# Four-bit rounding in a language-model tower: shift by a multiple of each value's power of two instead of counted thresholds

**Profiler page.** One profiled execution on the slowest core, in us unless ns is written; L12 is line 12 of the kernel. 1 busy time (PEld: TensorE's weight loads), 2 busy tenths in 40 slices (PEclk: granted clock), 3 DMA queues, 4 the chain that ended last, 5 costly groups with the idle time before them and its releaser, 6 DMA issues. The chain is left out here.

```text
span 3232.8 us, 46406 instructions
## 1 busy us (share of the span) xinstructions
PE 2394.2 (74%) x15308; PEld 1758.1 (54%) x15309; DVE 1831.9 (57%) x4330; ACT 925.8 (29%) x2174; POOL 486.3 (15%) x437
## 2 busy tenths in 40 slices
PE   4972882899994996546666187966768866799996
PEld 2752441788883564235555174644446654577764
DVE  4872443455553111479999836889957755222225
ACT  2750220455541111132222021111138731122221
POOL 5534003121122001100000012000010004300015
PEclk9995996899995998865555577978879967899999
DMA  5003112433227001010000001000026655221224
GB/s 174 2 26 113 54 55 76 152 95 90 79 79 243 26 28 35 19 62 10 10 10 4 12 4 57 1 0 0 0 95 236 235 199 196 96 63 62 63 72 123
DMA packets 225566, 238.79 MB, mean 74 GB/s; under 512 B 18684, under 2 KB 203261, under 8 KB 223357
## 3 DMA queue, kind: packets, MB, share of 16 engines
q1 hardware_dynamic: 213890, 205.26, 19.5%
q0 software_dynamic: 11520, 31.47, 3.1%
HBM read 132.25 MB, written 102.33 MB: 73 GB/s over the span
## 5 line engine op out<-in xcount | busy, mean ns | idle before, releaser
L1275 PE MATMUL f_up_ps<-f_up_w,f_xT 128*128 (+1 forms) x1228 | 462.6, 515 | 1.6 <-ACT f_xT L1181 1.6
L1291 PE MATMUL f_y_ps<-f_down_w,f_hT 128*128 (+3 forms) x1190 | 295.1, 388 | 15.9 <-DVE f_hT L1434 15.9
L1432 DVE TENSOR_SCALAR f_hT<-f_hT_ps 128x256 f32<-128x256 f32 (+1 forms) x196 | 93.2, 486 | 374.2 <-PE f_hT_ps L1281 374.2
L1275 PEld LDWEIGHTS f_up_ps<-f_up_w,f_xT 128*128 128x128 f32 x1228 | 222.8, 194 | 138.8 <-issue 69.0
L1291 PEld LDWEIGHTS f_y_ps<-f_down_w,f_hT 128*128 128x128 f32 (+1 forms) x1190 | 213.4, 191 | 50.2 <-DVE f_hT L1434 12.8
L1162 POOL DMA_INDIRECT f_yg<-slot_outputs,f_slot x112 | 107.6, 961 | 823.0 <-DMA slot_outputs<-f_y 767.6
L1749 PE MATMUL dn_scores<-dn_qT,dn_kT 32*128 32x128 f32 x512 | 121.2, 407 | 139.2 <-DVE dn_upper L1788 80.2
L1423 DVE TENSOR_TENSOR f_hid<-f_gate,f_up_ps 128x352 f32<-128x352 f32 x111 | 57.6, 519 | 243.4 <-ACT f_gate L1195 243.2
L1749 PEld LDWEIGHTS dn_scores<-dn_qT,dn_kT 32*128 32x128 f32 x512 | 103.9, 297 | 157.5 <-DVE dn_upper L1788 74.5
L778 DVE SCALAR_TENSOR_TENSOR a_prob<-a_ring,a_e 128x512 f32<-128x512 f32 x128 | 80.9, 684 | 182.5 <-PE a_ring L570 142.6
L1780 ACT ACTIVATE dn_decay<-dn_decays,dn_neg_G 128x128 f32<-128x128 f32 x256 | 73.2, 368 | 315.5 <-PE dn_decays L1759 315.5
(11 more groups left out here) (360 smaller groups left out, 5082.0 us busy)
## 6 DMA issues: line engine op xcount, KB each, us to landing
a_e<-a_skew SPq DMA_DIRECT2D x32, 1024.0 KB, 5.8
a_skew<-a_g SPq DMA_DIRECT2D x16, 2048.0 KB, 7.6
f_xTr<-slot_rows SPq DMA_DIRECT2D x141, 128.0 KB, 2.0
slot_outputs<-f_y SPq DMA_DIRECT2D x141, 128.0 KB, 1.7
a_skew<-a_g SPq DMA_DIRECT2D x16, 1024.0 KB, 4.7
f_up_w<-in_f_w SPq DMA_DIRECT2D x18, 704.0 KB, 11.2
slot_rows<-zeros SPq DMA_DIRECT2D x1, 10112.0 KB, 28.8
f_up_w<-in_f_w SPq DMA_DIRECT2D x8, 1024.0 KB, 14.3
```

Source lines behind the costliest of these rows:

```text
L1275: mm = pe.matmul(out, xT[:, c, :], up_w[:, e, c, lo:hi], start=c == 0 and not biased, stop=c == DC - 1)
L1291: mm = pe.matmul(psY[:, 0:D], hT[0:m, j, :], down_w[0:m, e, j, :], start=j == 0 and not biased, stop=j == NI - 1)
L1432: i_ = dve.tensor_scalar(hT[:, lo:hi, :], psH[:, c, 0:hi - lo, :], 1.0, None, ALU.mult)
```

**Starting point.**

- median time: 3243.76 us (3242.21 to 3244.52)
- profiled execution: time 3234.88 us, span 3232.8 us
- TensorE matmul busy: 2394.2 us (74%)
- VectorE busy: 1831.9 us (57%)
- ScalarE busy: 925.8 us (29%)
- GpSimd busy: 486.3 us (15%)
- mean granted clock of TensorE: 0.831 of full speed
- weights rounded: from about 2001 to 2082 us of the span
- turns of the four-bit stage: from about 2121 to 2375 us of the span

**Computes.**

```python
_GRID = jnp.array([0.0, 0.5, 1.0, 1.5, 2.0, 3.0, 4.0, 6.0])
_MID = jnp.array([0.25, 0.75, 1.25, 1.75, 2.5, 3.5, 5.0])

def fp4_quant_dequant(x):
    xb = x.reshape(shape[:-1] + (shape[-1] // BLOCK, BLOCK))
    scale = jnp.max(jnp.abs(xb), axis=-1, keepdims=True) / 6.0
    scale = jnp.maximum(scale, jnp.float32(1e-12))
    xn = xb / scale
    idx = jnp.searchsorted(_MID, jnp.abs(xn))
    q = _GRID[idx] * jnp.sign(xn) * scale
    return q.reshape(shape)

def fp4_linear(x, w):
    return jnp.einsum('bsk,nk->bsn', fp4_quant_dequant(x), fp4_quant_dequant(w))

gate = fp4_linear(x, w_gate)          # 256 -> 704
y = fp4_linear(x, w_up)               # 256 -> 704
h = jax.nn.silu(gate) * y
return fp4_linear(h, w_down)          # 704 -> 256
```

**Modification.** One rounding had 14 instructions on VectorE; it has 10. Before, seven comparisons counted the thresholds that the scaled magnitude lay above, one instruction added the two counts, and one put the sign bit back. After, the block's inverse scale is multiplied by just under one (a small instruction), the signed value is scaled, its exponent bits are masked out, these are raised to at least 1.0 and multiplied by 1.5 x 2^22, and this number is added and subtracted again, which leaves the value rounded to the grid. The magnitude serves the block's maximum only, and its tile is then used for the shift. One of three tiles is gone. The weights, the inputs and the hidden row all go through this code; what calls it stands unchanged, but for the number of steps in the counts of the semaphore.

```diff
-MIDS_HALF = (0.25, 0.75, 1.25, 1.75)
-MIDS_ONE = (2.5, 3.5)
-MID_TWO = 5.0
 FP4_BLOCK = 16
...
+    STEPS = 10
+    STEP_SHIFT = 1.5 * 2.0 ** 22
...
-        self.mag = sb(f"{name}_mag", [P, width])
-        self.half, self.one = sb(f"{name}_half", [P, width]), sb(f"{name}_one", [P, width])
+        self.mag, self.quot = sb(f"{name}_mag", [P, width]), sb(f"{name}_quot", [P, width])
...
-    STEPS = 4 + len(MIDS_HALF) + 1 + len(MIDS_ONE) + 3
...
         if n == 2:
             return dve.reciprocal(self.inv[:, :], self.scale[:, :])
         if n == 3:
-            return dve.tensor_tensor(blocks(mag), blocks(mag), self.inv[:, :].unsqueeze(2).to_broadcast(wide), ALU.mult)
-        if n == first_half:
-            return dve.tensor_scalar(half, mag, MIDS_HALF[0], None, ALU.is_gt)
-        if n < first_one:
-            return dve.scalar_tensor_tensor(out=half, in0=mag, scalar=MIDS_HALF[n - first_half], in1=half, op0=ALU.is_gt, op1=ALU.add)
-        if n == first_one:
-            return dve.tensor_scalar(one, mag, MID_TWO, 2.0, ALU.is_gt, ALU.mult)
-        if n < last_one:
-            return dve.scalar_tensor_tensor(out=one, in0=mag, scalar=MIDS_ONE[n - first_one - 1], in1=one, op0=ALU.is_gt, op1=ALU.add)
-        if n == last_one:
-            return dve.scalar_tensor_tensor(out=half, in0=half, scalar=0.5, in1=one, op0=ALU.mult, op1=ALU.add)
-        if n == last_one + 1:
-
-            return dve.scalar_tensor_tensor(out=half.bitcast(U32), in0=x.bitcast(U32), scalar=0x80000000, in1=half.bitcast(U32),
-                                            op0=ALU.bitwise_and, op1=ALU.bitwise_or)
-        return dve.tensor_tensor(blocks(out), blocks(half), self.scale[:, :].unsqueeze(2).to_broadcast(wide), ALU.mult)
+            return dve.tensor_scalar(self.inv[:, :], self.inv[:, :], 1.0 - 2.0 ** -23, None, ALU.mult)
+        if n == 4:
+            return dve.tensor_tensor(blocks(quot), blocks(x), self.inv[:, :].unsqueeze(2).to_broadcast(wide), ALU.mult)
+        if n == 5:
+            return dve.tensor_scalar(shift.bitcast(U32), quot.bitcast(U32), 0x7f800000, None, ALU.bitwise_and)
+        if n == 6:
+            return dve.tensor_scalar(shift, shift, 1.0, self.STEP_SHIFT, ALU.max, ALU.mult)
+        if n == 7:
+            return dve.tensor_tensor(quot, quot, shift, ALU.add)
+        if n == 8:
+            return dve.tensor_tensor(quot, quot, shift, ALU.subtract)
+        return dve.tensor_tensor(blocks(out), blocks(quot), self.scale[:, :].unsqueeze(2).to_broadcast(wide), ALU.mult)
```

More of the change, by code:

```diff
@@ L1498, in step @@
         wide = [P, self.n, FP4_BLOCK]
-        mag, half, one = self.mag[:, :], self.half[:, :], self.one[:, :]
-        first_half, first_one = 4, 4 + len(MIDS_HALF)
-        last_one = first_one + 1 + len(MIDS_ONE)
+        shift, quot = self.mag[:, :], self.quot[:, :]
         if n == 0:
-            return dve.tensor_reduce(self.scale[:, :], blocks(mag), AX.X, ALU.max)
+            return dve.tensor_reduce(self.scale[:, :], blocks(self.mag[:, :]), AX.X, ALU.max)
         if n == 1:
```

**Predicted.** VectorE was taken to bound the four-bit stage until TensorE came into play at about 11.3 us a turn. 14 x 4.8 = 67 us and 12 us made some 78 us less: 3166 us, between 3152 and 3187 us.

**Effect.** The edit saved 2.9% of the run time.

The changed kernel takes 3147.75 us (3144.52 to 3150.39) against 3243.28 us before (the median of the same four executions for which the table above has 3243.76 us): 95.5 us less, a ratio of 0.9714 (95% interval 0.9698 to 0.973). The forecast was 3166 us with a range from 3152 to 3187 us: the direction and the stage were right, and the gain was larger than even the favourable end of the range.

The account below looks back on a forecast made before the run.

Parts of the forecast that it names:

- The weights: While weights are rounded, VectorE follows matmuls that don't wait for it; six shorter roundings are worth about nothing.
- VectorE's part of a turn: Four-bit stage: VectorE's instructions in a turn fall by 5.4 us, from about 16.1 us to 10.7 us.
- TensorE's share: Four-bit stage: TensorE needs nearer 11 us at full clock, so a turn takes about 11.3 us, saving 4.8 us.
- last two turns, first two inputs: Four-bit stage: the two last turns save about 4 us each, two inputs rounded ahead about 2 us each: 12 us.
- the case that VectorE stays the limit: Four-bit stage: VectorE rather than TensorE still limits the turns; the kernel takes 3152 us, the range's lower end.
- The other side: Last layer: its 850 us run at a poorer granted clock and give the saving back, leaving 3245 us; slower: 0.02.

**Why the gain was larger than predicted.**

The forecast was 3166 us, 78 us less than before, with a range from 3152 to 3187 us; the kernel took 3147.75 us, 95.5 us less. The main cause of the outcome is the shorter stream of VectorE instructions in the turns of the four-bit stage: 14.79 us of instructions in a turn became 9.40 us, and 14 such turns make 75.5 of the 94.9 us that the stage lost.

**The weights were rightly counted as nothing.** The prediction said that VectorE, while it rounds the weights, follows matmuls that don't wait for it. The dense stage took 145.00 us before and after, and with the new rounding in the weights alone the kernel took 3240.54 us against 3240.26 us.

**VectorE's part of a turn was rightly priced.** The prediction had 5.4 us less in a turn. At the same wait of 0.77 us, a turn with the old rounding took 15.56 us and one with the new rounding 10.17 us: 5.39 us. When two pairs of VectorE instructions (each pair one on the input and one on the hidden row), worth 2.27 us, were added to the changed kernel, the turn went from 10.17 to 12.44 us and the kernel to 3190.57 us: VectorE sets the turn after the change too. Instructions of the same operand kind on the same number of elements took the same time in both kernels, within about 1%, raw-bit masks too (0.52 us for 704 elements).

**The step that failed is TensorE's share.** The prediction held that TensorE would become the limit, with a turn of about 11.3 us, and so put only 4.8 us of each turn in the sum. It came to this by taking TensorE's busy time in a stretch of many turns, 11.9 us for a turn at a mean granted clock of 0.85, scaling it to full clock, and adding the wait for a copy: nearer 11 us. The mean hid what was slow. The gate and up product took 4.90 us before and after: it ran at full clock already. What ran slow were the transposes of the hidden row and the down product, which stand behind the idle stretch of the turn: 1.32 and 5.23 us before, 0.88 and 2.86 us after. (The down product took 4.74 us on average in the old turns; 5.23 us is the turn that was read.) In that turn the granted clock was 0.60 during the transposes, 0.52 during the down product and 1.00 during the gate and up product, so full clock takes 2.8 us off the turn's work (6.55 us of transposes and down product become 3.74 us), where the scaling by 0.85 took off only 1.8 us. By instruction, TensorE's work in a turn at full clock is 0.44 + 0.88 + 2.86 + 4.90 = 9.08 us, and 10.03 us with the 0.95 us of waiting for the copy: already less than VectorE's turn. With the adding and subtracting of the shift (two VectorE pairs) taken away from the changed kernel, TensorE did become the limit, and its turn took 9.41 us. (It is less than 10.03 us because the records of consecutive products overlap there by 0.16 or 0.17 us at three joints, and the transposes took 0.38 and 0.82 us.) That is 0.76 us below the 10.17 us of the change, where the prediction had put it above. The windows bear out that the clock came back: in the turns after the change the granted clock was 0.99, against 0.80 before.

**A term was missing: the clock reached VectorE.** VectorE idled in each turn while ScalarE formed the magnitude of the hidden row, and ScalarE came to it only after it had copied the transposed row before. Faster transposes moved this forward. In twelve old turns in a row the wait followed the length of the transposes (0.87 to 1.54 us) to 0.01 us, and was 1.21 us with transposes of 1.32 us and 0.77 us with 0.87 us. VectorE's waits on that magnitude fell from 19.0 to 13.3 us over the 16 turns. In the old kernel, with products added in TensorE's gap and VectorE's instructions unchanged, the granted clock in the turns rose from 0.80 to 0.92 and the turns took 233.3 instead of 236.7 us; a turn there was 14.79 us and the wait, whether the wait was 0.77 or 1.81 us (this longer one came from the added products themselves, which held up the transposes). The total time of that kernel moved too little to be told from none (ratio 0.9997, 0.9983 to 1.001), so this part is shown by the traces alone.

The account of the 94.9 us, by the starts of the hidden rows' products:

| part | predicted | measured |
|---|---|---|
| 14 turns with both roundings, VectorE's instructions | 75.6 | 75.5 |
| the same turns, TensorE as limit | -8.4 | 0 |
| the same turns, shorter wait for the magnitude | 0 | 5.9 |
| last two turns, first two inputs | 12 | 13.5 |
| sum, us | 79 | 94.9 |

The first line of "predicted" is 14 x 5.4, and 4.8 us in a turn is that less 8.4 us; the prediction wrote some 78 us for its sum of 79. First to last hidden row fell from 236.7 to 151.0 us; 4.3 us of that belong to the turn without an input, and 81.4 us to the other 14. Their 5.9 us for the wait are the rest after 75.5 us; the waits themselves fell by 5.5 us in these turns, so that 0.4 us stays unassigned. Ahead of the first hidden row the stage lost 3.3 us, behind the last one 5.9 us: 4.4 us of instructions again, 1.0 us in the last down product (5.49 to 4.47 us), and 0.5 us in the change of stages.

**The range was too narrow on the good side.** Its lower end stood for the case that VectorE stays the limit, and that case came true. But the prediction's own terms for that case, 14 x 5.4 and 12 us, give 3156 us, since they leave the wait for the magnitude as it was; the end of 3152 us allowed only 4 us more, and the wait and the last turns brought 7.4 us more than the terms.

**The other side did not show.** The prediction's way to no gain was a poorer clock in the last layer. That layer took 840.1 us after 841.3 us, at 0.92 and 0.91.

In the turns the granted clock went with TensorE's idle time ahead of the input's transposes. It was 0.80 with some 3.6 us of it in a turn, 0.92 where added products filled most of it, 0.99 after the change, where it was gone in all but two turns, and 0.88 when two VectorE pairs opened it again. The Trainium skill, "TensorE: Matmul & The Clock Gate", section "What's actually happening", says that "the default state is throttled, and activity releases the throttle". These four kernels agree.

What stays open is why the filled gap did not bring the clock to 1.00 in each turn; the runs do not tell.

**What to carry to other kernels.**

Price the engine that would become the next limit by its own instructions in the timeline, after looking up the granted clock of each, and not by a window's busy time scaled with the window's mean clock: here what stood behind the gap was slow and the rest was not. Where a change narrows the gaps of TensorE, write a term for what full clock brings, also for waits that reach other engines by way of a transpose and a copy. And where a stage has an engine with no idle time at all, look twice before you count work taken off another one: here 22 us of VectorE work vanished behind matmuls without a trace in the time.

**What the runs showed of the hardware that was not expected.**

- In a stage with a mean granted clock of 0.80, the slow work was the work behind the gap. In the turn that was read, TensorE's idle stretch of 3.5 us was followed by transposes of 1.32 us at a granted clock of 0.60 and a down product of 5.23 us at 0.52, which took 0.88 and 2.86 us at full clock; the gate and up product took 4.90 us either way.
- The clock of one engine set the wait of another. VectorE's wait for a magnitude that ScalarE forms was 0.10 or 0.11 us less than the length of TensorE's transposes, in twelve turns in a row.
- Instruction streams on VectorE add up to the hundredth of a microsecond: 9.40 us without the wait after the change, 11.67 us with two more pairs of 1.13 us, and 14.79 us before, in one turn after another.
- A stage that the change does not touch, the delta-rule attention with a granted clock near 0.6, took 643.7 us in one execution and 652 to 654 us in five others. That difference is a tenth of the effect studied, and a reason to compare stage by stage rather than spans.
